# The last layer of a convolution kernel: one product of 256 columns for convolution and residual

## The chip, the cores and the metric

One core of a Trainium2 chip. The time is the device time of one execution in microseconds (us).

## What is computed

The input x has 8 images of 192 channels, 128 by 128 in float32. Two residual layers follow each other.

Layer 0: `x = x + conv(gn(x))`, where gn is a group normalisation over 32 groups and conv is a channel attention: a 1x1 convolution to q, k and v, a depthwise 3x3 convolution, normalised products of q and k, a softmax, the product with v, and a 1x1 projection.

Layer 1, the one that the change touches:

```
X_cat = concatenate([X, X[:, :, :, :-1]], axis=-1)
kernel = weights[:, :, :, idx]            # per channel, one row of 128 taps, 16 different values
out = conv(X_cat, kernel, feature_group_count=C) + bias
x = x + out                               # X here is gn(x)
```

So every row of 128 pixels of a channel is multiplied by a circulant 128 by 128 matrix of that channel's taps; the result is scaled by the group's 1/deviation and added to the channel's own pixels and a constant.

## The kernel before

Layer 0 (lines 348 to 1502) works image by image and writes its result z to a DRAM scratch, each pixel as two float16 halves, high and low, with the image transposed so that a pixel's column is the partition. Then a block of its own, lines 1528 to 1654, does layer 1. The change is in that block alone.

Layer 1 has 64 steps: 8 groups of CG = 24 channels, and in each the 8 images. A step has QUADS = 6 quads of QUAD = 4 channels. Buffers of step n have the index `s`, n modulo 2.

- SP loads (`load_z`, L1548) the z of a step, 1536 KB, into `zin[:, s]` as soon as the products of the step two before are done, and once in 8 steps (`load_wide`, L1540) the next group's table into `wide[:, g % 2]`. The table holds for each channel a high and a low float16 row, read shifted by one element in every partition, which makes the circulant matrix; the products read its columns in reverse.
- PE (L1573 to L1602) makes five products for each channel, all with 128 columns. The weights are z high (`z_hi`) or z low (`z_lo`), strided in `zin`. Convolution, in `conv`: z_hi by w_hi (L1596), z_hi by w_lo (L1597), z_lo by w_hi (L1599). Residual, in `res`: z_hi and z_lo by the identity `ident16` (L1598, L1600). A quad's four `conv` fill PSUM bank q % 3, its four `res` bank 3 + q % 3: a ring of three quads. PE waits for `quad_out` ahead of each quad, that is, for VectorE to be done with the quad three before.
- ACT (ScalarE, L1618) takes each channel's `res`, scales and shifts it by the `shift` of the channel and writes it to `mixed_out[:, s]`; ahead of a step it waits for `out_free` (L1611, released at L1570), the landing of the store of the step two before.
- DVE (VectorE, L1651) multiplies `conv` by the group's scale and adds it to `mixed_out` in place, one quad behind ACT, then frees the quad.
- POOL (GpSimd) issues the store of the step (L1567), 1536 KB, waits until it has landed and only then goes to the next: one store at a time.

At the opening PE waits for `b_in` (two small loads) and `held_made`, then makes the column sums `wsum` (L1579); from them VectorE makes `shift` for all images in 24 small operations (L1636 to L1641), for which ACT waits ahead of its first step.

Of the kernel before, what the change touches and what calls it, by code (L numbers as in the profile page):

```python
# [5 lines left out]
B, C, H, W = 8, 192, 128, 128  # L6
# [7 lines left out]
P = 128  # L14
# [39 lines left out]
CG = 24  # L54
# [5 lines left out]
def conv_kernel(nc, x, w_qk, w_dw, masks_in, select_in, w_proj_t, temperature, wide_w, wide_t, bias,  # L60
# [7 lines left out]
    with ctx:  # L68
        def sb(name, shape, dt=f32):
            return stack[-1].enter_context(nc.sbuf_tensor(name, shape, dt))  # L70
# [1436 lines left out]
        wide = sb("wide", [P, 2, CG, 2, W], f16)  # L1507
# [9 lines left out]
        held_made = sem("held_made")  # L1517
        wsum_ps = sem("wsum_ps")
# [7 lines left out]
        out_free = sem("out_free")  # L1526

# [3 lines left out]
        def _(sp):  # L1531
# [4 lines left out]
            def load_wide(g):  # L1536
                if g >= 2:
                    sp.wait_ge(quad_full, 2 * QUADS + (g - 1) * B * QUADS)

                sp.dma_start(wide[:, g % 2, :, :, :],  # L1540
                             bass.AP(tensor=tab_dram.tensor, offset=g * CG * 4 * W + 1,
                                     ap=[[1, P], [4 * W, CG], [2 * W, 2], [1, W]])).then_inc(wide_in[g % 2], 16)
# [17 lines left out]
        @block1.gpsimd  # L1560
        def _(pool):
            nc.gpsimd.memset(held[:, :], float(PIECE)).then_inc(held_made, 1)
            with pool.Fori(0, CGROUPS) as g:
                with pool.Fori(0, B // 2) as i:  # L1564
                    for s in range(2):
                        pool.wait_ge(quad_out, 3 + (g * B + i * 2 + s) * QUADS + QUADS)
                        pool.dma_start(out[bass.ds(i * 2 + s, 1), bass.ds(g * CG, CG), :, :].rearrange("b c h w -> h (b c) w"),  # L1567
                                       mixed_out[:, s, :, :]).then_inc(stored, 16)
                        pool.wait_ge(stored, (g * B + i * 2 + s + 1) * 16)
                        pool.sem_inc(out_free, 1)  # L1570
            pool.wait_ge(stored, 16 * CGROUPS * B)

        @block1.tensor  # L1573
        def _(pe):
            pe.sem_inc(quad_full, 2 * QUADS)
            pe.wait_ge(b_in, 32)
            pe.wait_ge(held_made, 1)

            nc.tensor.matmul(psum[7][:, 0:C], held[:, :], wsum_in[:, :], start=True, stop=True).then_inc(wsum_ps, 1)  # L1579
            with pe.Fori(0, CGROUPS // 2) as gp:  # L1580
                for gs_ in range(2):
                    pe.wait_ge(wide_in[gs_], (gp + 1) * 16)
                    pe.sem_inc(carried, 1)
                    with pe.Fori(0, B // 2) as i:
                        for s in range(2):
                            step = gp * (2 * B) + gs_ * B + i * 2 + s
                            pe.wait_ge(z_in[s], (gp * B + gs_ * (B // 2) + i + 1) * 16)
                            for q in range(QUADS):
                                pe.wait_ge(quad_out, step * QUADS + q + 1)
                                for k in range(QUAD):  # L1590
                                    c = q * QUAD + k
                                    z_hi, z_lo = zin[:, s, :, 0, c], zin[:, s, :, 1, c]
                                    w_hi, w_lo = wide[:, gs_, c, 0, ::-1], wide[:, gs_, c, 1, ::-1]
                                    conv = psum[q % 3][:, k * W:(k + 1) * W]
                                    res = psum[3 + q % 3][:, k * W:(k + 1) * W]
                                    nc.tensor.matmul(conv, z_hi, w_hi, start=True, stop=False, skip_group_check=True)  # L1596
                                    nc.tensor.matmul(conv, z_hi, w_lo, start=False, stop=False, skip_group_check=True)  # L1597
                                    nc.tensor.matmul(res, z_hi, ident16[:, :], start=True, stop=False, skip_group_check=True)  # L1598
                                    nc.tensor.matmul(conv, z_lo, w_hi, start=False, stop=True, skip_group_check=True)  # L1599
                                    last = nc.tensor.matmul(res, z_lo, ident16[:, :], start=False, stop=True,  # L1600
                                                            skip_group_check=True)
# [3 lines left out]
        def _(act):  # L1605
            act.wait_ge(shift_step, 1 + 3 * B)
            with act.Fori(0, CGROUPS) as g:
                with act.Fori(0, B // 2) as i:
                    for s in range(2):
# [4 lines left out]
                        for q in range(QUADS):  # L1614
                            act.wait_ge(quad_full, step * QUADS + 2 * QUADS + q + 1)  # L1615
                            for k in range(QUAD):
                                c = q * QUAD + k
                                last = nc.scalar.activation(mixed_out[:, s, c, :], psum[3 + q % 3][:, k * W:(k + 1) * W],  # L1618
# [5 lines left out]
        def _(dve):  # L1624
            dve.sem_inc(quad_out, 3)
            dve.sem_inc(out_free, 2)
            dve.wait_ge(wsum_ps, 1)
# [14 lines left out]
            with dve.Fori(0, CGROUPS) as g:  # L1642
                with dve.Fori(0, B // 2) as i:
                    for s in range(2):
                        step = g * B + i * 2 + s
                        sc = t_s1[:, bass.ds(i * 2 + s, 1), :].rearrange("p a g -> p (a g)")[:, bass.ds(g * (CG // GC), CG // GC)]
                        for q in range(QUADS):
                            dve.wait_ge(shifted, step * QUADS + q + 1)
                            for k in range(QUAD):
                                c = q * QUAD + k  # L1650
                                last = nc.vector.scalar_tensor_tensor(mixed_out[:, s, c, :], psum[q % 3][:, k * W:(k + 1) * W],  # L1651
# [52 lines left out]
```

## Time and profile before

| what | us |
|---|---|
| median of 3 runs | 5959.79 |
| the runs | 5953.39 to 5967.77 |
| the profiled execution | 5974.93 |
| its span, first to last instruction | 5973.3 |
| layer 1 in it, first product to end of span | 5249.0 to 5973.3 |

The profiled execution is one more execution, with the profiler on. Its times are told from the span's start. Busy time is the union of an engine's instructions; PEld is the loading of weights, which runs beside the products. A product's own duration covers its passage through the array, so products overlap: what counts is the distance between their starts. The granted clock is the share of full speed (2.4 GHz) that TensorE was given.

### The profile page before, as it was taken

How to read it: one execution, taken by the hardware profiler on the slowest of the kernel's cores; microseconds unless marked ns; L12 is line 12 of the kernel's file. 1: busy time of each engine (PE TensorE's matmuls, PEld its weight loads, DVE VectorE, ACT ScalarE, POOL GpSimd, SP SyncE). 2: the span in 40 equal slices, each digit the busy share in tenths (PEclk: the TensorE clock that was granted, in tenths of full speed). 3: DMA queues.
4: the chain of work that ended last, by engine and by line, in shares of the span. 5: the costliest groups of instructions: out<-in, count | busy, mean ns of one | idle time of the engine just before them, and what ended most of it. 6: DMA issues, size and time to landing. Idle time of an engine off the chain costs nothing. (4 is left out here: it accounts for less than half of the span.)

```text
span 5973.3 us, 264369 instructions
## 1 busy us (share of the span) xinstructions
PE 5170.1 (87%) x107186; PEld 4340.5 (73%) x107186; DVE 3755.0 (63%) x7968; ACT 2913.6 (49%) x6260; POOL 1678.5 (28%) x1682
## 2 busy tenths in 40 slices
PE   0799989888998899888989898989998899978887
PEld 0577767777777777776777677767777777867777
DVE  6665666566656766576656665666567665555655
ACT  0453445344544445344534453445444453467777
POOL 7102620064005600361017300740056003811111
PEclk9899999999999999999999999999999999988988
DMA  5898889887997899788978798889977996699998
GB/s 158 214 254 217 228 218 254 213 222 207 253 240 208 212 238 252 203 216 227 254 206 232 206 255 217 225 212 241 251 205 213 235 250 177 173 275 294 307 295 263
DMA packets 1677458, 1377.17 MB, mean 231 GB/s; under 512 B 1295776, under 2 KB 1474800, under 8 KB 1657200
## 3 DMA queue, kind: packets, MB, share of 16 engines
q1 hardware_dynamic: 1651184, 1266.80, 79.2%
q0 software_dynamic: 25600, 100.67, 5.9%
q8 instruction: 510, 8.36, 0.6%
q14 instruction: 164, 1.34, 0.1%
HBM read 819.34 MB, written 547.90 MB: 229 GB/s over the span
## 5 line engine op out<-in xcount | busy, mean ns | idle before, releaser
L895 PE MATMUL bank<-bands,space 128*128 128x48 f16 x76032 | 2120.0, 184 | 262.3 <-issue 170.3
L895 PEld LDWEIGHTS bank<-bands,space 128*128 128x128 f16 x76032 | 2058.9, 98 | 337.3 <-issue 203.5
L1233 DVE TENSOR_TENSOR space<-bank,space 128x512 f16<-128x512 f32 (+1 forms) x1280 | 810.3, 639 | 610.0 <-ACT space L719 606.4
L719 ACT ACTIVATE space<-bank 128x512 f16<-128x512 f32 (+1 forms) x1280 | 716.9, 560 | 824.8 <-PE bank L880 435.2
L735 ACT ACTIVATE rows_sp<-bank 128x384 f16<-128x384 f32 (+1 forms) x1056 | 497.6, 481 | 914.4 <-PE bank L895 910.2
L1248 DVE TENSOR_TENSOR rows_sp<-bank,rows_sp 128x384 f16<-128x384 f32 (+1 forms) x1056 | 556.4, 544 | 597.3 <-ACT rows_sp L735 590.1
L672 POOL MEMSET space<- 128x384 f32 x8 | 3.3, 418 | 2991.6 <-DVE m L1335 2991.6
L880 PE MATMUL bank<-xa_hi,w 128*128 (+1 forms) x2048 | 629.7, 389 | 100.3 <-DVE xb L1226 69.8
L1618 ACT ACTIVATE mixed_out<-bank,shift,t_sd 128x128 f32<-128x128 f32 x1536 | 556.6, 474 | 172.3 <-PE bank L1600 128.9
L880 PE MATMUL bank<-xb,w 128*128 (+1 forms) x2048 | 625.9, 388 | 3.5 <-issue 3.5
L955 PE MATMUL bank<-m,rows_sp 128*128 128x192 f16 x5120 | 590.1, 249 | 24.7 <-DVE space L1268 16.6
L1651 DVE SCALAR_TENSOR_TENSOR mixed_out<-bank,t_s,mixed_out 128x128 f32<-128x128 f32 x1536 | 432.8, 345 | 281.1 <-ACT mixed_out L1618 277.6
L663 POOL TENSOR_TENSOR sq<-space 128x384 f32<-128x384 f32 x512 | 424.8, 830 | 576.3 <-ACT space L753 531.4
L1268 DVE SCALAR_TENSOR_TENSOR space<-bank,space 128x192 f16<-128x192 f32 x1024 | 316.1, 349 | 421.2 <-ACT space L753 418.7
L666 POOL TENSOR_TENSOR space<-space,sq 128x384 f32<-128x384 f32 x512 | 516.9, 1009 | 40.2
L664 POOL TENSOR_TENSOR space<-space 128x384 f32<-128x384 f32 x512 | 518.2, 1012 | 0.0
L1596 PE MATMUL bank<-wide,zin 128*128 128x128 f16 x1536 | 379.9, 247 | 141.9 <-DVE mixed_out L1651 129.6
L749 ACT ACTIVATE space<-bank 128x384 f16<-128x384 f32 x512 | 251.9, 492 | 472.0 <-DMA z_scratch<-space 255.4
L742 ACT ACTIVATE rows_sp<-bank 128x384 f16<-128x384 f32 (+1 forms) x528 | 254.1, 483 | 383.8 <-PE bank L941 179.6
L955 PEld LDWEIGHTS bank<-m,rows_sp 128*128 128x128 f16 x5120 | 393.1, 99 | 37.1 <-issue 20.6
L880 PE MATMUL bank<-xa_lo,w 128*128 (+1 forms) x1024 | 397.9, 389 | 0.0
L880 PEld LDWEIGHTS bank<-xb,w 128*128 128x128 f16 x2048 | 204.3, 100 | 253.8 <-issue 21.8
(154 smaller groups left out, 8438.8 us busy)
## 6 DMA issues: line engine op xcount, KB each, us to landing
y_scratch<-space SPq DMA_DIRECT2D x768, 288.0 KB, 7.6
space<-y_scratch SPq DMA_DIRECT2D x176, 864.0 KB, 6.6
space<-y_scratch SPq DMA_DIRECT2D x88, 1728.0 KB, 7.8
space<-yv_scratch SPq DMA_DIRECT2D x176, 864.0 KB, 4.6
stage<-in_x SPq DMA_DIRECT2D x480, 256.0 KB, 4.2
zin<-z_scratch SPq DMA_DIRECT2D x64, 1536.0 KB, 7.7
out<-mixed_out POOLq DMA_DIRECT2D x64, 1536.0 KB, 9.1
z_scratch<-space SPq DMA_DIRECT2D x168, 576.0 KB, 5.2
```

The lines of the kernel that those rows point to most:

```text
L663: nc.gpsimd.tensor_tensor(sq[:, :], zf[:, slot, :], zf[:, slot, :], ALU.mult).then_inc(pool_step, 1)
L664: nc.gpsimd.tensor_tensor(sum_z, sum_z, zf[:, slot, :], ALU.add).then_inc(pool_step, 1)
L666: nc.gpsimd.tensor_tensor(sum_q, sum_q, sq[:, :], ALU.add).then_inc(z_summed, 1)
L719: nc.scalar.activation(slab[:, :, 0, 1:1 + W], rows(bank[:, 0:nr * W]), ACT.Copy).then_inc(y_hi, 1)
L735: nc.scalar.activation(tile_out(q, 0, nr), tile_in(s, q, nr), ACT.Copy).then_inc(qk_hi, 1)
L880: last = nc.tensor.matmul(bank[:, :], w1[:, low, wblk, c0:c1], win[blk], start=k == 0, stop=k == len(PRODUCTS) - 1, skip_group_check=True)
L895: last = nc.tensor.matmul(bank[:, i * BAND:i * BAND + nr * TC], tile[:, g_in + i, dx:dx + W], bands[:, w_low, g_band + i, dx, 0:nr * TC], ...
L955: nc.tensor.matmul(out_ps, vt[:, r, blk * P:(blk + 1) * P], m16[:, low, wblk, :], start=n == 0, stop=False, skip_group_check=True)
L1233: nc.vector.tensor_tensor(slab[:, :, 1, 1:1 + W], rows(bank[:, 0:nr * W]), slab[:, :, 0, 1:1 + W], ALU.subtract).then_inc(y_split, 1)
L1248: nc.vector.tensor_tensor(tile_out(q, 1, nr), tile_in(s, q, nr), tile_out(q, 0, nr), ALU.subtract)\
L1618: last = nc.scalar.activation(mixed_out[:, s, c, :], psum[3 + q % 3][:, k * W:(k + 1) * W], ACT.Identity, scale=sd[:, c // GC:c // GC + 1] ...
L1651: last = nc.vector.scalar_tensor_tensor(mixed_out[:, s, c, :], psum[q % 3][:, k * W:(k + 1) * W], sc[:, c // GC:c // GC + 1], mixed_out[:, ...
```

## The change

The table gets a third row between the high and the low one, a mirrored identity, made once for both buffers: by POOL for buffer 1 and by VectorE for buffer 0. As the products read the rows in reverse, it is the identity again. One product with 256 columns, `wide[:, gs_, c, 0:2, ::-1]`, makes high table and identity at once, so a channel takes three products: z_hi by 256 columns, z_hi by w_lo (128), z_lo by 256 columns. In PSUM a channel's `conv` and `res` now lie side by side, two channels to a bank, and a quad takes banks 2(q % 3) and 2(q % 3) + 1. The table's load becomes two DMAs, one for each row. PE waits for both mirrors ahead of its first product.

```diff
-        wide = sb("wide", [P, 2, CG, 2, W], f16)
+        wide = sb("wide", [P, 2, CG, 3, W], f16)
...
+        mirror = ident16[:, ::-1].rearrange("p (a w) -> p a w", a=1).to_broadcast([P, CG, W])
+
+        def both(q, k):
+            at = (k % 2) * 2 * W
+            return psum[q % 3 * 2 + k // 2][:, at:at + 2 * W].rearrange("p (t w) -> p t w", t=2)
...
-                sp.dma_start(wide[:, g % 2, :, :, :],
-                             bass.AP(tensor=tab_dram.tensor, offset=g * CG * 4 * W + 1,
-                                     ap=[[1, P], [4 * W, CG], [2 * W, 2], [1, W]])).then_inc(wide_in[g % 2], 16)
+                for low in range(2):
+                    sp.dma_start(wide[:, g % 2, :, low * 2, :],
+                                 bass.AP(tensor=tab_dram.tensor, offset=(g * CG * 2 + low) * 2 * W + 1,
+                                         ap=[[1, P], [4 * W, CG], [1, W]])).then_inc(wide_in[g % 2], 16)
...
             nc.gpsimd.memset(held[:, :], float(PIECE)).then_inc(held_made, 1)
+            nc.gpsimd.tensor_copy(wide[:, 1, :, 1, :], mirror).then_inc(mirrored, 1)
...
             pe.wait_ge(held_made, 1)
+            pe.wait_ge(mirrored, 2)
...
-                    pe.wait_ge(wide_in[gs_], (gp + 1) * 16)
+                    pe.wait_ge(wide_in[gs_], (gp + 1) * 32)
...
-                                    w_hi, w_lo = wide[:, gs_, c, 0, ::-1], wide[:, gs_, c, 1, ::-1]
-                                    conv = psum[q % 3][:, k * W:(k + 1) * W]
-                                    res = psum[3 + q % 3][:, k * W:(k + 1) * W]
-                                    nc.tensor.matmul(conv, z_hi, w_hi, start=True, stop=False, skip_group_check=True)
-                                    nc.tensor.matmul(conv, z_hi, w_lo, start=False, stop=False, skip_group_check=True)
-                                    nc.tensor.matmul(res, z_hi, ident16[:, :], start=True, stop=False, skip_group_check=True)
-                                    nc.tensor.matmul(conv, z_lo, w_hi, start=False, stop=True, skip_group_check=True)
-                                    last = nc.tensor.matmul(res, z_lo, ident16[:, :], start=False, stop=True,
-                                                            skip_group_check=True)
+                                    w_hi, w_lo = wide[:, gs_, c, 0:2, ::-1], wide[:, gs_, c, 2, ::-1]
+                                    made = both(q, k)
+                                    nc.tensor.matmul(made, z_hi, w_hi, start=True, stop=False, skip_group_check=True)
+                                    nc.tensor.matmul(made[:, 0, :], z_hi, w_lo, start=False, stop=False, skip_group_check=True)
+                                    last = nc.tensor.matmul(made, z_lo, w_hi, start=False, stop=True, skip_group_check=True)
...
-                                last = nc.scalar.activation(mixed_out[:, s, c, :], psum[3 + q % 3][:, k * W:(k + 1) * W],
+                                last = nc.scalar.activation(mixed_out[:, s, c, :], both(q, k)[:, 1, :],
...
             dve.sem_inc(out_free, 2)
+            nc.vector.tensor_copy(wide[:, 0, :, 1, :], mirror).then_inc(mirrored, 1)
...
-                                last = nc.vector.scalar_tensor_tensor(mixed_out[:, s, c, :], psum[q % 3][:, k * W:(k + 1) * W],
+                                last = nc.vector.scalar_tensor_tensor(mixed_out[:, s, c, :], both(q, k)[:, 0, :],
```

## Rows read from the trace of the kernel before

**Rows 1.** The page: busy time by engine; DMA issues with median us to landing.

```profile
PE 5170.1 (87%) x107186; PEld 4340.5 (73%) x107186; DVE 3755.0 (63%) x7968; ACT 2913.6 (49%) x6260; POOL 1678.5 (28%) x1682
...
out<-mixed_out POOLq DMA_DIRECT2D x64, 1536.0 KB, 9.1
```

**Rows 2.** Groups by line, 5240 to 5974: busy us, mean ns, idle and releasers.

```profile
L1618 ACT ACTIVATE mixed_out<-bank,shift,t_sd 128x128 f32<-128x128 f32 x1536 | 556.6, 474 | 172.3 <-PE bank L1600 128.9 <-POOLq L1570 41.4 <-issue 0.7
L1651 DVE SCALAR_TENSOR_TENSOR mixed_out<-bank,t_s,mixed_out 128x128 f32<-128x128 f32 x1536 | 432.8, 345 | 281.1 <-ACT mixed_out L1618 277.6
L1596 PE MATMUL bank<-wide,zin 128*128 128x128 f16 x1536 | 379.9, 247 | 141.9 <-DVE mixed_out L1651 129.6 <-DMA zin<-z_scratch 11.3
```

**Rows 3.** Busy time by stretch: us (x instructions) per engine, granted clock, DMA share, GB/s.

```profile
5283.70:5344.00 60.30, 49.40 (x716) 47.73 (x715) 40.57 (x144) 50.29 (x141) 8.54 (x6) 1.00 0.97 311
5574.00:5614.00 40.00, 32.87 (x477) 31.75 (x476) 27.04 (x96) 33.26 (x93) 5.69 (x4) 1.00 0.98 313
5344.00:5574.00 230.00, 184.27 (x2407) 178.30 (x2406) 135.24 (x480) 175.29 (x484) 28.46 (x20) 0.90 0.93 294
5614.00:5954.50 340.50, 276.75 (x3611) 268.14 (x3611) 202.99 (x721) 263.48 (x726) 42.67 (x30) 0.88 0.91 289
```

**Rows 4.** Timeline of POOL, its stores: start us, us, [idle before, releaser].

```profile
5293.29 1.42 POOL L1567 DMA_DIRECT2D out<-mixed_out  x1 [8.16 <-DVE mixed_out L1651]
5303.73 1.42 POOL L1567 DMA_DIRECT2D out<-mixed_out  x1 [9.02 <-DVE mixed_out L1651]
...
5887.52 1.42 POOL L1567 DMA_DIRECT2D out<-mixed_out  x1 [10.02 <-DVE mixed_out L1651]
...
5932.18 1.42 POOL L1567 DMA_DIRECT2D out<-mixed_out  x1 [10.44 <-DVE mixed_out L1651]
```

**Rows 5.** Timeline of ACT, a step at full clock, then one at low.

```profile
5302.78 4.30 ACT L1618 ACTIVATE mixed_out<-bank,shift,t_sd 128x128 f32<-128x128 f32 x12 [0.95 <-POOLq L1570]
5307.40 4.30 ACT L1618 ACTIVATE mixed_out<-bank,shift,t_sd 128x128 f32<-128x128 f32 x12 [0.32 <-PE bank L1600]
...
5902.81 1.51 ACT L1618 ACTIVATE mixed_out<-bank,shift,t_sd 128x128 f32<-128x128 f32 x4 [1.16 <-PE bank L1600]
5904.91 1.51 ACT L1618 ACTIVATE mixed_out<-bank,shift,t_sd 128x128 f32<-128x128 f32 x4 [0.59 <-PE bank L1600]
```

**Rows 6.** Timeline of PE, its products of the last layer.

```profile
5290.50 0.23 PE L1596 MATMUL bank<-wide,zin 128*128 128x128 f16 x1
...
5290.82 0.23 PE L1596 MATMUL bank<-wide,zin 128*128 128x128 f16 x1
...
5295.84 0.28 PE L1596 MATMUL bank<-wide,zin 128*128 128x128 f16 x1 [1.85 <-DVE mixed_out L1651]
...
5566.30 0.28 PE L1596 MATMUL bank<-wide,zin 128*128 128x128 f16 x1 [2.93 <-DVE mixed_out L1651]
...
5900.28 0.33 PE L1596 MATMUL bank<-wide,zin 128*128 128x128 f16 x1 [3.13 <-DVE mixed_out L1651]
...
5900.83 0.31 PE L1596 MATMUL bank<-wide,zin 128*128 128x128 f16 x1
...
5901.36 0.31 PE L1596 MATMUL bank<-wide,zin 128*128 128x128 f16 x1
```

**Rows 7.** Timelines of SP, PE, DVE and ACT at the last layer's opening.

```profile
5234.92 0.42 SPq L1540 DMA_DIRECT2D wide<-wide_table  x1
...
5238.05 1.00 PE L1579 MATMUL bank<-wsum_in,held 16*128 16x192 f32 x2 [8.45 <-DMA bias_row<-in_bias]
...
5248.52 0.36 DVE L1641 TENSOR_TENSOR shift<-shift,bias_row 128x192 f32<-128x192 f32 x1
...
5251.71 1.51 ACT L1618 ACTIVATE mixed_out<-bank,shift,t_sd 128x128 f32<-128x128 f32 x4 [18.98 <-PE bank L1600]
```

**Rows 8.** Groups of POOL by line and form, whole span.

```profile
L664 POOL TENSOR_TENSOR space<-space 128x384 f32<-128x384 f32 x512 | 518.2, 1012 | 0.0
...
L656 POOL CAST bands<-rows_sp 128x2304 f16<-128x2304 f32 x3 | 6.3, 2104 | 0.2
```

More of the change, by code:

```diff
@@ L1517, in conv_kernel @@
         held_made = sem("held_made")
+        mirrored = sem("mirrored")
         wsum_ps = sem("wsum_ps")
```

## The prediction

> **What bounds the kernel now.** The page comes first. PE is busy for 87% of the span [rows 1], which invites the thought that fewer products mean less time. But the change is in layer 1 alone, the last 724 us, so I read that stretch by itself. The groups by line [rows 2] show three engines that all wait for each other: PE stands 129.6 us for VectorE (L1651), ACT 128.9 us for PE and 41.4 us for POOL, and VectorE 277.6 us for ACT. None is full. The page also has the store with 9.1 us from issue to landing [rows 1], 64 times.
>
> The table by stretch [rows 3] splits the layer in two kinds. Where the granted clock stays at 1.00 (5283.7 to 5344 and 5574 to 5614) 10 stores go out in 100.3 us, 10.03 us a step, with the DMA engines busy for 0.97 of the time. In the rest the clock's mean is 0.90 and 0.88 and a step takes 11.4 us (50 stores in 570.5 us); of these the undisturbed ones take 11.17 us ((5932.18 - 5887.52) / 4) [rows 4].
>
> The timelines tell what closes the loop at full clock. A store issued at 5293.29 lands after some 9.1 us, at 5302.4; ACT, held by POOL, starts the step two later at 5302.78 [rows 4, 5]. ACT needs 2 x 4.62 = 9.2 us less the last gap of 0.3, VectorE ends its last quad 1.2 us later (an estimate: four of its 345 ns less their overlap, [rows 2]), POOL issues the store 0.7 us on, and it lands 9.1 us later. 0.4 + 8.9 + 1.2 + 0.7 + 9.1 = 20.3 us for two steps, 10.15 each, beside the 10.03 seen. **The loop is output buffer, ACT, VectorE, store, landing; PE is in it only where it makes ACT wait.**
>
> How fast PE is: a channel's five products start 0.32 us apart in sum (5290.50 to 5290.82), 0.064 each [rows 6]. ACT's channel takes (4.30 + 0.32) / 12 = 0.385 us with its wait [rows 5], and 0.36 us without, an estimate from those 4.30 us. So warm PE is ahead by 10% and then stands at the ring: 1.85 us idle in the step at 5295.84 [rows 6]. At the low clock (1.2 GHz) a channel takes 0.53 us (5900.83 to 5901.36), and ACT's quads come 2.10 us apart instead of about 1.5 [rows 5, 6]. There PE does bind, for two or three quads in every second step; that is the 1.14 us a step between the two kinds.
>
> **The change, part by part.** (1) Columns: a channel has 5 x 128 = 640 before and 256 + 128 + 256 = 640 after. At low clock 0.53 / 5 = 0.106 us per 128 columns; if that is the columns' own time, which half the clock suggests, it is 0.053 us at full clock. The 0.064 seen then hold 0.011 of something else for each product. Two of the five go, so the gain at full clock lies between 5 x 0.064 - (0.107 + 0.064 + 0.107) = 0.042 us a channel and nothing (if 256 columns cost twice 0.064). I take 0.042, because the low clock's rows are of the same products. At low clock I take nothing: 640 columns either way, exactly where PE binds. Below nothing is not excluded; a wide product that stalled on its longer read would have to lose 0.04 us before ACT's 0.36 is reached.
>
> The Trainium skill, page "TensorE: Matmul & The Clock Gate", section "Back-to-back issue gap", gives some 81 ns for each product of 128 columns in a stream of weight loads and products, and 131 ns for 512. By it five take 0.405 us, more than ACT's channel, and three some 0.28: PE would be the bound now, and the change would be worth up to 0.04 us for each of 1536 channels, 64 us. The trace doesn't agree: 64 ns.
>
> (2) What reaches ACT. With the ring full, PE waits until VectorE frees a quad, and ACT's fourth quad comes late by the 0.32 us gap, of which some 0.2 is there without PE too (12 x 0.36 = 4.3 of 4.62 leaves 0.3 at most as PE's part). A quad made 0.17 us sooner, less 0.05 for the longer last product, takes off 0.12 us once in each loop of two steps: 5 loops at full clock, 0.6 us. In the slow kind only the last quad after the clock is back gains, some 0.05 us in 25 loops, 1.2 us. Together -1.8 us; bounds 0 and -0.3 us in all 32 loops, -10 us.
>
> (3) Opening. POOL copies 3072 elements a partition and PE's first product now waits for it. Nearest row: a cast of 2304 in 2.10 us, so 2.8 us; at the worst 1.01 us for 384, 8.1 us [rows 8]. It starts about 5234.3, beside the small loads for which PE waits until 5238.05 [rows 7]. 2.8 us end at 5237.1: hidden. At 8.1 us the sums start 4.3 us late; `shift` then ends at 5248.88 + 4.3 = 5253.2 instead of ahead of ACT's start at 5251.71 [rows 7]: +1.5 us. VectorE's copy is beside it, on an engine that idles until the sums come; the same bounds hold. I take 0; bounds 0 and +1.5.
>
> (4) The second table DMA. Same bytes and the same rows of 128 elements, one more issue on SP, 0.42 us [rows 7], ahead of the first z load: +0.4 us at the opening, where PE waits for z; bounds 0 and +1. Later ones stand ahead of loads that SP holds back anyway until a step's products are done.
>
> (5) PSUM: ACT reads one quad, VectorE the one before, PE writes a third, in separate banks as before. ACT's and VectorE's instructions and their counts don't change, nor does the store. Price 0, hidden by nothing: it is the same work.
>
> Sum: -1.8 + 0 + 0.4 = -1.4 us. Against the profiled execution's own 5974.93 that is 5973.5; it lies 15.1 us above the median of the runs, so against the median it is 5958.4, and I say **5958**. The measurement tells a change of this kernel from none at about 0.2%, 12 us.
>
> **The rivals.** *A, slower: the clock falls in more steps.* PE does the same columns in less time and stands longer between quads and at the full ring. Now the clock holds after standing for 1.85 us and once for 2.93 us, and is low where it stood for 3.13 us [rows 6]. The wait grows by the 0.15 us that the last quad of the ring ends sooner; if that, or the gaps between quads that grow by 0.17 us, is enough, the ten steps at full clock go over to 11.17 us: +11.4 us. A further quad at 2.10 instead of 1.5 us in every second step is +19 more. So 5970 to 5989, and 5973 as its likeliest. It decides as soon as a stretch of low clock appears in steps such as that at 5302.78, which have none. For it: 2.93 against 3.13 is a thin margin between the two rows. Against: in most quads PE is paced by VectorE, so the columns that it makes in a stretch hardly change, and such a step goes from 1.85 to 2.00, short of the 2.93 that was still borne. The skill's same page, section "A second HAM failure mode: psum-queue depth-cycling", says that cycling through PSUM banks can leave PE short rests that swing its clock between two levels; the trace agrees in that the clock swings while PE stands at the ring, and by that rule longer rests mean rival A.
>
> *B, faster: the clock holds.* Shorter stretches in which ACT waits bring PE back sooner. If all 50 slow steps went to 10.03 us, (11.17 - 10.03) x 50 = -57 us, 5903; a third of it, 5940. The DMA share of 0.97 [rows 3] bars anything below. Against it: PE restarts when VectorE frees a quad, which the change doesn't move.
>
> *C, faster: PE is the bound after all,* as its 87% has it, and every channel's 0.042 us counts: x 1536 = -65 us, 5895. Against it: PE waits 129.6 us for VectorE. The skill's 81 ns for each product, above, is the rule by which this would be so; the trace disagrees.
>
> *D: the change doesn't do what it says:* 256 columns cost twice 0.064. Then +0.4, 5960.
>
> **How the numbers follow.** Forecast (no bound is moved) with D: 0.68. A 0.15, nearly all beyond +12 us counted as slower, with 0.02 from a worse opening: slower 0.15, the rest of it same. B 0.13, most beyond -12 us. C 0.03. So faster 0.15, same 0.70, slower 0.15. The likeliest case has its own range 5949 to 5962, widened by the 7 us by which runs lie off the median: 5945 to 5968. For 8 in 10 it reaches to the first third of B and into A: 5932 to 5976.
>
> **What would show it.** Right: products with 256 columns start about 0.107 us after each other at full clock and a channel takes 0.28; at low clock still 0.53; PE busy falls in layer 1, its wait for VectorE grows by some 1536 x 0.04 = 60 us; ACT's 4.30 and VectorE's 345 ns stand; stores at full clock still 10.0 us apart and the table by stretch has again some ten steps at 1.00. Wrong: a mean clock of layer 1 that moves by more than 0.02 either way (A or B), stores at full clock under 9.8 us apart (C), ACT's start later than 5253 (the opening).

## The result, and the profile after

The change made the kernel slower: 5997.86 us in the median of 6 runs (5988.54 to 6010.15) against 5956.68 us of 6 runs of before, a ratio of 1.0055 with a 95% interval of 1.0036 to 1.0074. (The ratio on record is not the quotient of the two medians, which lie 41 us apart and would give 1.0069.) Twelve further runs of the changed kernel gave 1.0042 (1.0028 to 1.0056) against 28 of before; a 29th run of before fell in the chip's slow state, 8401 us at a clock of 0.705, and is left out. By the two ratios the loss is some 25 to 33 us, at least twice the 12 us that the prediction took as what can be told. The forecast was 5958 us, within 0.2% of before, and the range ended at 5976.

The page of the changed kernel, its lines for busy time and for the store:

```profile
PE 5167.5 (86%) x104114; PEld 4280.7 (71%) x104114; DVE 3760.2 (63%) x7969; ACT 2905.9 (48%) x6260; POOL 1678.7 (28%) x1683
...
out<-mixed_out POOLq DMA_DIRECT2D x64, 1536.0 KB, 9.0
```

Over the whole span PE is busy for as long as before [rows 1] with 3072 products fewer; in layer 1 alone its busy time fell from 578.8 to 552.6 us, and the rest of the span took that up. The store lands in the same median time. By line, in layer 1 alone:

```profile
L1624 ACT ACTIVATE mixed_out<-bank,shift,t_sd 128x128 f32<-128x128 f32 x1536 | 552.4, 477 | 192.7 <-PE bank L1607 114.3 <-POOLq L1579 75.1 <-issue 0.9
L1605 PE MATMUL bank<-wide,zin 128*128 128x256 f16 x1536 | 469.6, 306 | 184.5 <-DVE mixed_out L1658 160.3 <-DMA zin<-z_scratch 21.0
...
L1658 DVE SCALAR_TENSOR_TENSOR mixed_out<-bank,t_s,mixed_out 128x128 f32<-128x128 f32 x1536 | 432.7, 345 | 297.6 <-ACT mixed_out L1624 292.8
```

Against [rows 2]: VectorE has the same 345 ns, ACT 477 ns for 474. PE waits 160.3 us for VectorE where it waited 129.6, so what it gained it stands. ACT waits longer behind POOL (the landed store), 75.1 us for 41.4, and PE for z, 21.0 us for 11.3; of these last, 11.4 and 9.9 are the wait ahead of the first product. These single rows don't show the loss by themselves, as the experiments tell; ACT's idle time as a whole does, 192.7 us for 172.3.

The table by stretch, the two long stretches at full clock first, then the rest:

```profile
5303.00:5353.00 50.00, 39.86 (x362) 35.57 (x362) 33.80 (x120) 42.56 (x120) 7.10 (x5) 1.00 0.96 310
5514.00:5550.00 36.00, 27.85 (x252) 24.79 (x252) 22.54 (x80) 27.75 (x79) 4.26 (x3) 1.00 0.98 307
5353.00:5514.00 161.00, 120.04 (x984) 105.38 (x984) 92.39 (x328) 119.49 (x333) 19.87 (x14) 0.88 0.89 288
5550.00:5990.00 440.00, 332.35 (x2735) 291.43 (x2736) 256.91 (x912) 329.46 (x916) 54.35 (x39) 0.89 0.88 284
```

At full clock the stores are (5353.57 - 5313.31) / 4 = 10.07 us apart by the timeline below, as before. The other stretches take 161 / 14 = 11.5 and 440 / 39 = 11.3 us a step, at a clock of 0.88 and 0.89 (0.90 and 0.88 in [rows 3]). The timeline of POOL:

```profile
5313.31 1.42 POOL L1576 DMA_DIRECT2D out<-mixed_out  x1 [8.17 <-DVE mixed_out L1658]
5323.59 1.42 POOL L1576 DMA_DIRECT2D out<-mixed_out  x1 [8.86 <-DVE mixed_out L1658]
...
5353.57 1.42 POOL L1576 DMA_DIRECT2D out<-mixed_out  x1 [8.50 <-DVE mixed_out L1658]
5365.87 1.42 POOL L1576 DMA_DIRECT2D out<-mixed_out  x1 [10.88 <-issue]
5382.86 1.42 POOL L1576 DMA_DIRECT2D out<-mixed_out  x1 [15.57 <-DMA out<-mixed_out]
```

This is where a table load falls: the store issued at 5365.87 lands after 16.1 us, and the next goes out 17.0 us later. Of 64 stores in this trace six took more than 13 us (the longest 16.6); in the trace of before one did, 14.0 us. The two ACT batches of a step at full clock, and PE's products there:

```profile
5322.76 4.29 ACT L1624 ACTIVATE mixed_out<-bank,shift,t_sd 128x128 f32<-128x128 f32 x12 [1.06 <-POOLq L1579]
5327.23 4.29 ACT L1624 ACTIVATE mixed_out<-bank,shift,t_sd 128x128 f32<-128x128 f32 x12 [0.18 <-PE bank L1607]
```

```profile
5320.59 0.27 PE L1605 MATMUL bank<-wide,zin 128*128 128x256 f16 x1
5320.70 0.22 PE L1606 MATMUL bank<-wide,zin 128*128 128x128 f16 x1
5320.75 0.28 PE L1607 MATMUL bank<-wide,zin 128*128 128x256 f16 x1
5320.87 0.27 PE L1605 MATMUL bank<-wide,zin 128*128 128x256 f16 x1
...
5315.86 0.33 PE L1605 MATMUL bank<-wide,zin 128*128 128x256 f16 x1 [1.88 <-DVE mixed_out L1658]
```

At full clock products with 256 columns start 0.11 and 0.12 us before the next and the one with 128 columns 0.05: 0.28 us a channel, for 0.32 in [rows 6]. At the low clock a channel takes 0.533 us in both kernels, by the median distance of their starts in the two traces. ACT's second batch follows after 0.18 us, for 0.32 in [rows 5].

The opening:

```profile
5253.51 2.73 POOL L1571 COPY wide<-ident 128x3072 f16<-128x3072 f16 x1
...
5253.59 3.47 DVE L1633 COPY wide<-ident 128x3072 f16<-128x3072 f16 x1 [0.71 <-PEq L1502]
...
5257.21 0.98 PE L1589 MATMUL bank<-wsum_in,held 16*128 16x192 f32 x2 [8.29 <-DMA bias_row<-in_bias]
5269.54 0.43 PE L1605 MATMUL bank<-wide,zin 128*128 128x256 f16 x1 [11.36 <-DMA zin<-z_scratch]
```

POOL's mirror takes 2.73 us, VectorE's 3.47, and the column sums start at 5257.21, 3.9 us after the block's first instruction (5253.36), as before (5238.05, 4.0 us after 5234.05). PE's first product comes 16.2 us after the block's start, where it came 14.9 us after it before, held by the z load. ACT's first operation follows it, 18.9 us after the block's start for 17.7.

**Where the time is.** From the first product of layer 1 to the end of the span the trace of before has 5973.3 - 5249.0 = 724.3 us and this one 6008.5 - 5269.5 = 739.0: +14.7 us. Of the other 20 us, 1.2 are the opening and 19.4 lie in layer 0, whose code is untouched. The last operation of layer 0's line L1268 starts at 5223.9 in the trace of before and at 5243.3 here; in the twelve other traces of this study, all with the same operations there, it starts anywhere from 5214.0 to 5250.7. So that part is the scatter of single executions, and only many runs against many can give the ratio.

### The profile page after: what moved, and what is told of

It reads as the page before. It is cut to its first block and busy times, and to the rows that moved or that the text cites. A ratio compares the mean times of both kernels' runs of the same rounds, so it can differ in the third digit from the quotient of the medians.

```text
span 6008.5 us, 258235 instructions
## 1 busy us (share of the span) xinstructions
PE 5167.5 (86%) x104114; PEld 4280.7 (71%) x104114; DVE 3760.2 (63%) x7969; ACT 2905.9 (48%) x6260; POOL 1678.7 (28%) x1683
## 5 line engine op out<-in xcount | busy, mean ns | idle before, releaser
L1624 ACT ACTIVATE mixed_out<-bank,shift,t_sd 128x128 f32<-128x128 f32 x1536 | 552.4, 477 | 192.7 <-PE bank L1607 114.3
L1605 PE MATMUL bank<-wide,zin 128*128 128x256 f16 x1536 | 469.6, 306 | 184.5 <-DVE mixed_out L1658 160.3
L1268 DVE SCALAR_TENSOR_TENSOR space<-bank,space 128x192 f16<-128x192 f32 x1024 | 316.1, 349 | 435.1 <-ACT space L753 432.4
L1607 PE MATMUL bank<-wide,zin 128*128 128x256 f16 x1536 | 466.6, 304 | 0.0
L1605 PEld LDWEIGHTS bank<-wide,zin 128*128 128x128 f16 x1536 | 240.3, 156 | 231.5 <-DVE mixed_out L1658 206.6
```

The lines of the kernel that those rows point to most:

```text
L1605: nc.tensor.matmul(made, z_hi, w_hi, start=True, stop=False, skip_group_check=True)
L1607: last = nc.tensor.matmul(made, z_lo, w_hi, start=False, stop=True, skip_group_check=True)
L1624: last = nc.scalar.activation(mixed_out[:, s, c, :], both(q, k)[:, 1, :], ACT.Identity, scale=sd[:, c // GC:c // GC + 1], bias=sh[:, c:c + 1])
```

## The experiments

Each is the kernel before or the changed one with the edit shown. The cuts leave out what only follows from it, such as PE's count of landings to wait for (32 or 64 in place of 16) and shifted indices. The ratio is to the runs of before on the same chip; the chips differ between some experiments, so kernels are compared by their ratios.

**The changed kernel again, for a second trace.** No edit.

> The changed kernel once more, for a second trace of it. In the first one layer 0, whose code is the same, ended 19.4 us later than in the trace of before (the last L1268 at 5243.3 against 5223.9), and layer 1 took 739.0 us from its first product to the end of the span against 724.3. Theory 1 (the split table load costs time in layer 1 alone): layer 1 again 735 to 742 us, layer 0 anywhere from 5220 to 5245 by chance, ratio 1.003 to 1.007. Rival (something in the change makes layer 0 slower too): layer 0's end again beyond 5240.

Measured: 1.0042 (1.0028 to 1.0056). Layer 1 744.5 us, layer 0's mark at 5235.1; four stores took 14.9 us or more. The loss stands in these runs too, and layer 1 has it again. The rival that layer 0 becomes slower falls with the later traces: one of the changed products without any loss had its mark at 5220.9.

**Only the two table DMAs**, in the kernel before.

```diff
-                sp.dma_start(wide[:, g % 2, :, :, :],
-                             bass.AP(tensor=tab_dram.tensor, offset=g * CG * 4 * W + 1,
-                                     ap=[[1, P], [4 * W, CG], [2 * W, 2], [1, W]])).then_inc(wide_in[g % 2], 16)
+                for low in range(2):
+                    sp.dma_start(wide[:, g % 2, :, low, :],
+                                 bass.AP(tensor=tab_dram.tensor, offset=(g * CG * 2 + low) * 2 * W + 1,
+                                         ap=[[1, P], [4 * W, CG], [1, W]])).then_inc(wide_in[g % 2], 16)
```

> The kernel before with the table loaded by two DMAs, high row and low row, and nothing else of the change. Theory 1: stores of 16 us at the group changes, layer 1 at 736 to 742 us, ratio 1.002 to 1.004. Rival A or a slow write of spread rows: layer 1 at 722 to 728 us, ratio 0.999 to 1.001.

Measured: 1.0042 (1.0021 to 1.0063), layer 1 738.8 us. Five products, the old PSUM, no mirror, and the whole loss. Its groups by line and its stores around the first table load:

```profile
L1619 ACT ACTIVATE mixed_out<-bank,shift,t_sd 128x128 f32<-128x128 f32 x1536 | 554.9, 476 | 190.1 <-PE bank L1601 104.1 <-POOLq L1571 84.3 <-issue 0.5
...
L1597 PE MATMUL bank<-wide,zin 128*128 128x128 f16 x1536 | 377.5, 246 | 165.1 <-DVE mixed_out L1652 140.5 <-DMA zin<-z_scratch 23.6
```

```profile
5338.44 1.42 POOL L1568 DMA_DIRECT2D out<-mixed_out  x1 [8.35 <-DMA out<-mixed_out]
5351.56 1.42 POOL L1568 DMA_DIRECT2D out<-mixed_out  x1 [11.70 <-issue]
5368.92 1.42 POOL L1568 DMA_DIRECT2D out<-mixed_out  x1 [15.94 <-DMA out<-mixed_out]
```

ACT waits 84.3 us for POOL (41.4 in [rows 2]), 190.1 us in all (172.3), and the store issued at 5351.56 holds the next back for 17.4 us. That the two table DMAs are what costs is shown; which of these waits carries it is not, as the next experiment warns.

**Only the PSUM layout**, in the kernel before.

```diff
-                                    conv = psum[q % 3][:, k * W:(k + 1) * W]
-                                    res = psum[3 + q % 3][:, k * W:(k + 1) * W]
+                                    bank, at = psum[q % 3 * 2 + k // 2], (k % 2) * 2 * W
+                                    conv, res = bank[:, at:at + W], bank[:, at + W:at + 2 * W]
...
-                                    nc.tensor.matmul(res, z_hi, ident16[:, :], start=True, stop=False, skip_group_check=True)
+                                    nc.tensor.matmul(res, z_hi, ident16[:, :], start=False, stop=False, skip_group_check=True)
```

> The kernel before with its five products, but with convolution and residual of a channel side by side in PSUM as in the change (the residual's first product goes without start, the convolution's has cleared the bank). Theory 1: no difference, layer 1 at 722 to 728 us, ratio 0.999 to 1.001. Rival (the shared bank makes ACT or VectorE slower): ACTIVATE above 474 ns or L1651 above 345 ns in the mean and a longer layer 1.

Measured: 0.9986 (0.9966 to 1.0005), layer 1 719.1 us, ACTIVATE 478 ns for 474, L1651 unchanged. No effect on the time that can be told. A caution came with it: this trace, with one table DMA, also has four stores of 14.8 us or more, up to 17.0. A long store is therefore no proof. The later traces without any loss have them too: two of 15 us or more in a3_one_apart, four each in b4_two_halves and b6_planes. Nor is ACT's wait for POOL by itself: it is 80.4 us here with PE's share down to 88.6. Which of the two ends ACT's wait differs from trace to trace; their sum with the few others is 170 us here, as before.

**The changed kernel with its table DMAs two steps apart.**

```diff
-                if g + 1 < CGROUPS:
-                    load_wide(g + 1)
-                with sp.Fori(1, B // 2) as i:
+                if g + 1 < CGROUPS:
+                    load_wide(g + 1, (0,))
+                load_z(g, 1)
+                if g + 1 < CGROUPS:
+                    load_wide(g + 1, (1,))
+                with sp.Fori(2, B // 2) as i:
```

> The changed kernel with its two table DMAs two steps apart: the high rows after the first pair of z loads of a group, the low rows after the second. If two table DMAs at once are the whole loss: no store above 14 us in layer 1, layer 1 at 715 to 727 us, ratio 0.998 to 1.001. Rival A (the three products or the mirror cost something by themselves): layer 1 at 735 us or more, ratio 1.003 or more.

Measured: 0.9993 (0.9976 to 1.0011), layer 1 721.8 us, the longest store 11.6 us. The loss is gone with everything else of the change in place: three products, mirror, PSUM, waits. (The first group's two DMAs still go together, and the opening takes 26.2 us as in the changed kernel.) Its DMAs, issue to landing:

```profile
out<-mixed_out POOLq DMA_DIRECT2D x63, 1536.0 KB, 9.1
zin<-z_scratch SPq DMA_DIRECT2D x61, 1536.0 KB, 7.8
wide<-wide_table SPq DMA_DIRECT2D x13, 768.0 KB, 13.6
```

**How many, or how cut?** In the kernel before, four DMAs at once (the first edit) and two of another cut, each with both rows of half of the channels (the second).

```diff
+                for part in range(4):
+                    low, c0 = part % 2, part // 2 * (CG // 2)
+                    sp.dma_start(wide[:, g % 2, c0:c0 + CG // 2, low, :],
+                                 bass.AP(tensor=tab_dram.tensor, offset=((g * CG + c0) * 2 + low) * 2 * W + 1,
+                                         ap=[[1, P], [4 * W, CG // 2], [1, W]])).then_inc(wide_in[g % 2], 16)
...
+                for c0 in (0, CG // 2):
+                    sp.dma_start(wide[:, g % 2, c0:c0 + CG // 2, :, :],
+                                 bass.AP(tensor=tab_dram.tensor, offset=(g * CG + c0) * 4 * W + 1,
+                                         ap=[[1, P], [4 * W, CG // 2], [2 * W, 2], [1, W]])).then_inc(wide_in[g % 2], 16)
```

> The kernel before with each group's table in four DMAs at once (high and low row of each half of the channels). If what costs is the number of table DMAs under way beside the store and the z load, which share the engines' time with them, it is worse than two: stores caught by it above 17 us, ratio 1.006 to 1.010. Rival (what costs is that rows of high and low go apart, 256 bytes to each place in SBUF, whatever the number): as with two, 1.003 to 1.005. Rival (the two-load result was chance): 0.999 to 1.001.

> The kernel before with each group's table in two DMAs, one for each half of the 24 channels, each with both rows, as the one DMA has them. Number of DMAs: ratio 1.003 to 1.005, layer 1 at 735 to 742 us. Rival (high and low apart): 0.999 to 1.001.

Measured: four 1.0029 (1.0008 to 1.0050), two halves 0.9997 (0.9982 to 1.0012). My theory that the number of table DMAs under way costs the time falls: two at once cost nothing that can be told when each takes both rows, and four, for which it asked 1.006 or more, stay at or below 1.0050. What costs is that high and low rows go in different DMAs. The intervals of these two kernels still touch (1.0008 to 1.0012), so this rests on all the kernels below together. The Trainium skill, page "DMA: Bandwidth & Descriptors", section "Rules for kernel authors", advises to coalesce many small transfers into one large transfer, as those under 64 KB are mostly overhead. A half of a table has 768 KB, and the cut by channel, free here, agrees that such halves aren't small in that sense.

**Is it the place in SBUF?** The changed kernel with one DMA, whose rows go to places 512 bytes apart, each followed by a place for the mirror.

```diff
+        wide = sb("wide", [P, 2, CG, 2, 2, W], f16)
...
+                sp.dma_start(wide[:, g % 2, :, :, 0, :].rearrange("p c t w -> p (c t) w"),
+                             bass.AP(tensor=tab_dram.tensor, offset=g * CG * 4 * W + 1,
+                                     ap=[[1, P], [2 * W, CG * 2], [1, W]])).then_inc(wide_in[g % 2], 16)
```

> The changed kernel with one table DMA: each row of 256 bytes, high or low, is followed in SBUF by a place for the mirror, so one regular pattern fills 48 places 512 bytes apart. Theory 1b (what costs is high and low rows going in two DMAs at the same time): ratio 0.998 to 1.001, and PE waits for the mirror as in the change without harm. Rival (what costs is rows that don't lie next to each other in SBUF): bursts of table packets of 13 to 14 us as in the change against 11.8 before, ratio 1.003 or more.

Measured: 1.0008 (0.9988 to 1.0028), layer 1 719.1 us. Rows apart in SBUF cost nothing that can be told, and three products with one load are worth nothing that can be told either. (a1_one_load, one DMA straight into rows 0 and 2 of the three, did not give a result; this kernel stands for it.)

**Is it the spacing in DRAM?** Two DMAs at once, high and low, as in b1_two_loads, but the table in two planes, so that a DMA reads rows 512 bytes apart, not 1024. Layer 0's two stores of the table (L386) are turned to match.

```diff
-        tab_dram = nc.dram_tensor("wide_table", [C, 2, 2 * W], f16).ap()
+        tab_dram = nc.dram_tensor("wide_table", [2, C, 2 * W], f16).ap()
...
+                                 bass.AP(tensor=tab_dram.tensor, offset=(low * C + g * CG) * 2 * W + 1,
+                                         ap=[[1, P], [2 * W, CG], [1, W]])).then_inc(wide_in[g % 2], 16)
```

> The kernel before with two table DMAs at once as in b1_two_loads (one of high rows, one of low rows), but the table in DRAM is laid out in two planes, so that each DMA reads rows 512 bytes apart in place of 1024. If what costs is the spacing of the rows that one DMA reads, the bursts of 256-byte packets fall from 13 to 14.6 us to some 12 and the ratio to 0.998 to 1.001. Rival (high and low rows fetched by two DMAs cost it wherever they lie, for instance by how they are written): bursts of 13 us or more, ratio 1.003 or more.

Measured: 1.0005 (0.9993 to 1.0018), layer 1 715.6 us. The loss goes with how the table lies in DRAM. The edit changes two things at once: the spacing of the rows that one DMA reads, and that in b1_two_loads the two DMAs read rows that alternate, here rows in two places far apart. ACT's groups in layer 1 of this kernel, beside b1_two_loads' above:

```profile
L1619 ACT ACTIVATE mixed_out<-bank,shift,t_sd 128x128 f32<-128x128 f32 x1536 | 552.0, 478 | 168.4 <-PE bank L1601 93.7 <-POOLq L1571 73.7 <-issue 0.4
```

The wait for POOL is nearly as long, 73.7 us for 84.3, but all of ACT's idle time is 168.4 us for 190.1. The landing times of b1_two_loads and of b6_planes (count, KB each, median us from issue to landing):

```profile
out<-mixed_out POOLq DMA_DIRECT2D x61, 1536.0 KB, 9.1
zin<-z_scratch SPq DMA_DIRECT2D x60, 1536.0 KB, 8.1
wide<-wide_table SPq DMA_DIRECT2D x12, 768.0 KB, 16.8
```

```profile
out<-mixed_out POOLq DMA_DIRECT2D x63, 1536.0 KB, 8.9
zin<-z_scratch SPq DMA_DIRECT2D x61, 1536.0 KB, 8.2
wide<-wide_table SPq DMA_DIRECT2D x12, 768.0 KB, 16.6
```

The medians hardly differ; the packets do. For the six tables that load beside the steps, the time from the first to the last packet of 256 bytes of a table (6144 packets each), counted from each trace's packets:

```
kernel           DRAM rows read by a DMA   six bursts, us                       mean   ratio
before           512 bytes apart           12.4 11.9 11.8 11.9 11.8 11.7        11.9   1
b2_packed_psum   512                       12.7 12.8 12.2 12.6 12.5 11.8        12.4   0.9986
a3_one_apart     512                       11.9 12.6 12.4 11.6 11.3 11.6        11.9   1.0008
b4_two_halves    512                       12.7 12.7 11.7 12.2 12.5 12.3        12.4   0.9997
b6_planes        512                       12.8 12.0 12.9 12.7 12.5 12.5        12.6   1.0005
after            1024                      14.1 13.0 14.1 14.2 13.0 13.1        13.6   1.0055
a0_again         1024                      13.8 12.9 13.8 13.5 14.2 12.7        13.5   1.0042
b1_two_loads     1024                      14.6 13.2 14.0 13.6 12.7 13.1        13.5   1.0042
b3_four_loads    1024                      15.0 12.9 14.2 14.2 13.1 15.3        14.1   1.0029
```

The two kinds differ in mean by at least 0.9 us, and the ratios divide in the same place: every interval of the first five kernels contains 1, none of the last four does. Two stretches, each from the first to the last packet of a table, in b1_two_loads and then in b6_planes:

```profile
5340.70:5355.30 14.60, 10.15 (x138) 9.88 (x139) 8.56 (x31) 10.28 (x29) 1.42 (x1) 0.94 0.91 260
...
5337.10:5349.90 12.80, 8.89 (x129) 8.63 (x130) 7.37 (x28) 9.26 (x28) 1.42 (x1) 1.00 1.07 293
```

In the long burst the DMA engines move 260 GB/s for 293, and their packets fill less of the time, 0.91 for 1.07. So it isn't that a packet takes longer (19.6 ns in the mean in b1_two_loads' burst, 20.0 in b6_planes'); the packets follow each other less closely.

The two tables that load at the opening, ahead of the steps, say more. The first takes 7.8 to 8.1 us in all eight kernels that read 512 bytes apart and 8.8 to 10.1 in the six with 1024. The second takes 7.8 to 8.6 us in the first five kernels of the table and 8.1 to 8.2 in the last four, no longer. So the 1024 spacing stretches a table in some surroundings and not in others.

Layer 1 by itself took 724.3, 719.1, 719.1, 726.0 and 715.6 us in the first five traces (mean 720.8) and 739.0, 744.5, 738.8 and 723.1 in the last four (mean 736.3), in the table's order: 15.5 us more, though the 723.1 of b3_four_loads lies among the first five. Six bursts longer by some 1.4 us (13.7 for 12.2 in the mean of each kind) would be 9 us of it, an estimate, if each holds its step up by as much. The rest was not followed to a wait. At the opening, ahead of that count, from L1268's last start to the first product of layer 1, it is 26.2, 26.3, 26.4 and 27.4 us against 24.9 to 25.1, at least 1.1 us more, in keeping with the first table's longer burst.

Where the two DMAs of the 1024 spacing go two steps apart (a2_spread) each half, 3072 packets, takes 7.7 to 8.9 us in the loop, more for both than any whole table, and it costs nothing that can be told. With the output loop open, below, such halves take 9.6 us in the mean (w2_out4_three), those cut by channel 8.7 and 8.9 (w3_out4_five, w4_out4_three). No second table DMA runs beside these, so alternate rows read by two DMAs at once can't be all of it; how much each of the two has in b1_two_loads stays open.

**Does PE's gain pay where the output loop is open?** Four kernels with four output buffers and two stores under way. In w1 all else is as before; w3 also has the table in two halves of the channels, two steps apart; w4 has w3's loads and the three products, the mirror placed as in a3_one_apart; w2 has the three products and the loads of a2_spread. A small store of `held` goes ahead of the others and opens the count.

```diff
# w1_out4, on the kernel before
-        mixed_out = sb("mixed_out", [P, 2, CG, W])
+        mixed_out = sb("mixed_out", [P, 4, CG, W])
...
+                                       mixed_out[:, s, :, :]).then_inc(stored[s % 2], 16)
+                        pool.wait_ge(stored[(s + 1) % 2], (g * (B // 2) + i * 2 + (1, 1, 2, 2)[s]) * 16)
+                        pool.sem_inc(out_free, 1)
```

> The kernel before with four output buffers in place of two, and two stores under way in place of one (a small store of held ahead of them opens the count). If the loop output buffer, ACT, VectorE, store, landing is what bounds layer 1, it opens: a step falls from 11.3 us in the mean to between 9.8 (the DMA engines, busy for 0.97 of 10.03 us at full clock) and 10.4, layer 1 from 724 to 630 to 670 us, ratio 0.985 to 0.991. Rival (PE at low clock or the DMA engines bound it anyway): ratio above 0.996.

Measured: 0.9904 (0.9881 to 0.9927), 5914.33 us, layer 1 671.2 us, just over the 670 expected. The table by stretch (full clock, the first table load, all of the steady part) and two waits of it:

```profile
5262.00:5326.00 64.00, 56.59 (x819) 54.66 (x818) 46.14 (x164) 58.90 (x166) 9.95 (x7) 1.00 1.00 333
5326.00:5370.00 44.00, 33.07 (x455) 32.00 (x454) 24.84 (x89) 31.77 (x89) 4.27 (x3) 0.88 0.92 301
5262.00:5850.00 588.00, 480.13 (x6791) 464.00 (x6790) 381.94 (x1356) 486.55 (x1358) 79.65 (x56) 0.95 0.96 318
```

```profile
ACT mixed_out L1622 <- PE bank L1604: 99.9, 110, 10.5
...
PE bank L1600 <- DMA zin<-z_scratch: 58.1, 10, 9.7
```

Seven stores in 64 us, (5323.4 - 5276.5) / 5 = 9.4 us a step by their issues, below the 9.8 expected as a floor from the DMA share of 0.97; PE now waits 58 us for z, which is late at each table load, and ACT no longer waits for POOL at all. That the loop from output buffer to landing set the step is shown.

> Three products, the table DMAs two steps apart, four output buffers and two stores under way. With four buffers and the one table DMA of before, a step took 9.4 us and six stalls of some 9 us for z stood at the table loads. Theory: the spread loads take most of the stalls away: layer 1 at 610 to 640 us (668 with four buffers alone), ratio 0.981 to 0.987. Rival (the DMA engines, at 1.00 in those steps, give the time back elsewhere): 0.988 to 0.992.

> As w2_out4_three, but with the five products of before (the two table DMAs each take half of the channels, two steps apart). If ACT's 24 operations and their waits set the step of 9.4 us, three products instead of five are worth at most 0.2 us a step, 0.2% of the time: both ratios within 0.002 of each other. Rival (PE is what binds once the stores are out of the way): this one 0.004 or more above the other.

> As w3_out4_five in its loads (each table DMA takes both rows of half of the channels, two steps apart) and its four output buffers, but with the three products of the change; the mirror is a place of its own behind each row. It tells three products from five where the output loop is open. Theory (ACT sets the step, PE's gain has nowhere to go): ratio within 0.002 of w3's 0.9854, that is 0.983 to 0.988. Rival (three products hold w2 back, by a lower clock): 0.988 or more. Rival (they pay where the loop is open): 0.982 or less.

w2 (three products, high and low rows two steps apart) gave 0.9877 (0.9844 to 0.9911), w3 (five products) 0.9854 (0.9820 to 0.9888), w4 (three products, w3's loads, four runs) 0.9847 (0.9824 to 0.9870). Layer 1 took 644.4, 629.7 and 630.2 us. w2 lies just outside what was expected of it (0.987 and 640 us), on the side of its longer table halves, but its interval holds the other two ratios. The steady part and three ACT batches of w3, then of w4:

```profile
5262.00:5850.00 588.00, 512.03 (x7323) 494.96 (x7322) 412.40 (x1465) 524.23 (x1466) 86.63 (x61) 0.99 1.01 344
```

```profile
5293.74 4.29 ACT L1626 ACTIVATE mixed_out<-bank,shift,t_sd 128x128 f32<-128x128 f32 x12 [0.39 <-PE bank L1608]
5298.36 4.30 ACT L1626 ACTIVATE mixed_out<-bank,shift,t_sd 128x128 f32<-128x128 f32 x12 [0.33 <-PE bank L1608]
5303.04 4.29 ACT L1626 ACTIVATE mixed_out<-bank,shift,t_sd 128x128 f32<-128x128 f32 x12 [0.38 <-PE bank L1608]
```

```profile
5290.00:5880.00 590.00, 488.39 (x4395) 437.39 (x4396) 413.10 (x1468) 525.33 (x1468) 87.44 (x62) 0.97 1.00 342
```

```profile
5326.36 4.29 ACT L1631 ACTIVATE mixed_out<-bank,shift,t_sd 128x128 f32<-128x128 f32 x12 [0.23 <-issue]
5330.84 4.29 ACT L1631 ACTIVATE mixed_out<-bank,shift,t_sd 128x128 f32<-128x128 f32 x12 [0.18 <-PE bank L1614]
5335.36 4.29 ACT L1631 ACTIVATE mixed_out<-bank,shift,t_sd 128x128 f32<-128x128 f32 x12 [0.23 <-issue]
```

In w3 a step's batches start 9.30 us apart (5293.74 to 5303.04), in w4 9.00 (5326.36 to 5335.36): ACT's wait at the fourth quad falls from 0.33 to 0.18 us. Yet 588 us hold 61 stores in w3 and 590 us 62 in w4, 9.64 and 9.52 us a step. Where the rest goes was not followed: w4 has the lower clock, 0.97 for 0.99, and its PE waits 41 us for z in place of 18 behind the first product. Three products or five can't be told apart, 0.9847 and 0.9854. These two are the best kernels here, 1.5% faster than before, and the products have no part in it that can be told.

## Why the prediction was wrong

**The step that failed is (4), the second table DMA.** It had "same bytes and the same rows of 128 elements, one more issue on SP" and took +0.4 us with bounds of 0 and +1, all at the opening. Measured by itself it is the whole loss, 1.0042, some 25 us (interval 13 to 38 by the same arithmetic on 5968 us). The bytes and rows are the same, but each DMA reads every other row of the table, and that makes a table's burst longer, 13.5 us for 11.9, beside stores and z loads of a loop in which the store's landing is a link. I had written down that the DMA engines are busy for 0.97 of the time there and used it only as a floor for rival B, without asking what a slower table load does to the stores beside it. As a floor it was wrong too: with two stores under way a step took 9.4 us. The opening part was +1.2 us, just over its bound, and not by the extra issue on SP either: with two DMAs and planes (b6_planes) it is 25.0 us as before.

**What bounds the kernel** was read rightly: four output buffers and two stores under way gave 0.9904, and ACT's waits for POOL were gone. That the low clock explains the slow steps was not borne out as far: by the table of stretches layer 1 had a mean clock of 0.94 in b2_packed_psum and 0.90 in before, with ratios that can't be told apart.

**(1) The products** were as priced: 0.28 us a channel for the 0.278 of the sum, 0.32 before. At low clock a channel stayed at 0.533 us, as forecast. PE's wait for VectorE grew by 31 us, where the prediction looked for some 60.

**(2) What reaches ACT** was priced at 0.12 us for each loop; the gap fell by 0.14, from 0.32 to 0.18. At full clock the stores stayed 10.07 us apart. As a whole, a2_spread and a3_one_apart, the change without its table DMAs, came to 0.9993 and 1.0008, where -1.8 us (0.9997) was forecast; the measurement can't tell these apart, nor from no change.

**(3) The mirrors** took 2.73 us (2.8 forecast) and 3.47 us, and were hidden.

**(5) PSUM**: nothing, as b2_packed_psum shows.

**The rivals.** A ended on the measured side, but by another mechanism: PE did stand longer (160.3 us for 129.6), and the mean clock of layer 1 was 0.90 both in the changed kernel's first trace and in that of before; with three products and spread loads it was 0.90 too, at no loss. b1_two_loads has the whole loss with the five products of before, so A is not needed for it. B and C did not occur; with the output loop open (w3 and w4) the three products gave nothing that can be told either. The Trainium skill's 81 ns for a product, by which C would have held, stays contradicted by the 64 ns of [rows 6]. I had no rival in which a DMA costs more than its bytes, and so none reached 5998. (The four chances of the prediction add up to 0.99.)

**Left open**: why tables read by alternate rows take longer beside the steps and at the first load and not at the second, what the spacing and what the alternation of two DMAs have in it, and by what waits the 15.5 us of layer 1, and the difference to the 25 us of the ratios, come about. A kernel with the planes and the three products was not run.

## What to carry to other kernels

Fewer products pay only where PE sets the step; follow the loop of buffers (here output buffer, ACT, VectorE, store, landing) before counting instructions. When a change forces a transfer to be cut in two, look at what addresses each half reads in DRAM: cut by channel it was free, cut by alternate rows it cost 0.4% of the whole kernel, and laying the table out in planes took the cost away. Single waits in a trace (ACT for POOL, a store of 16 us) looked like the cause and stood in lossless kernels too; a kernel with only the suspected edit settled it. Where stores wait for each other, two more buffers and a second store under way gave 1.0%, and with a periodic load spread over two steps 1.5%.

## What was not expected of the hardware

- Two DMAs at once that each read every other row of 256 bytes (1024 bytes apart) stretched a burst of 6144 packets beside the steps to 13.5 us from the 11.9 of one DMA; with the rows 512 bytes apart two DMAs took 12.4 to 12.6. The packets took no longer; the engines moved 260 GB/s for 293 (b1_two_loads, b6_planes).
- The last start of layer 0's L1268, the same operation in all of the 14 traces, lay between 5214.0 and 5250.7 us. So a difference of 20 us between two single traces of this kernel may be scatter.
- The DMA engines' share of 0.97 with one store under way was not their limit in bytes: with two under way they moved 333 GB/s in w1_out4's steps without a table load and 344 in all of w3_out4_five's steady part, in place of 311 ([rows 3]).
